# Splitting values into half-precision pairs straight from PSUM, and a reordered first batch

**Trace summary.** How to read it: one execution, slowest core, us unless ns; L and a number is a source line. 1 busy time by engine, 2 the same in 40 slices (tenths; PEclk the granted TensorE clock), 3 DMA queues, 4 the chain that set the end, 5 groups by cost and what they waited for, 6 DMA issues and landing times.

```text
span 2218.2 us, 33797 instructions
## 1 busy us (share of the span) xinstructions
PE 2065.1 (93%) x12965; PEld 1296.2 (58%) x13076; DVE 1682.2 (76%) x3213; ACT 840.7 (38%) x1470; POOL 597.3 (27%) x494
## 2 busy tenths in 40 slices
PE   6539999999999999999999999999999999999998
PEld 5416465574746556474756657475665747565564
DVE  5976786878777788878778787877878787786863
ACT  3314344343434334343433434343443434344341
POOL 3204132241313223231313324131332413132230
PEclk9759999999999999999999999999999999999999
DMA  6111021120302112120212212021211203121021
GB/s 214 56 47 57 30 82 53 39 87 20 102 22 88 47 54 81 27 93 15 91 43 67 67 29 96 10 96 39 72 63 29 96 10 101 34 81 53 20 67 39
DMA packets 68904, 134.02 MB, mean 60 GB/s; under 512 B 8453, under 2 KB 12165, under 8 KB 68741
## 3 DMA queue, kind: packets, MB, share of 16 engines
q1 hardware_dynamic: 66102, 129.22, 18.1%
q10 hardware_dynamic: 2640, 2.62, 0.4%
HBM read 114.58 MB, written 17.24 MB: 59 GB/s over the span
## 4 chain that ended last, share of the span: by engine, by line
PE 54%; DVE 29%; issue 7%; ACT 4%; another core or an unknown queue 1%; POOL 1%; DVEq 0%; ACTq 0%
PE ps L1556 23%; PE ps L1404 18%; DVE mix L1118 13%; PE ps L1504 7%; PE ps L1461 2%; DVE seq_hi L1159 2%; PE ps L1489 1%; DVE c2f L1250 1%; DVE h_lo L1094 1%; DVE c2f L1265 1%; DVE E L1290 1%; DVE LT L1290 1%; DVE xc_lo L1279 1%; PE ps L1430 1%
## 5 line engine op out<-in xcount | busy, mean ns | idle before, releaser
L1556 PE MATMUL ps<-seq_hi,w_hi 128*128 128x256 f16 x1856 | 507.7, 274 | 24.1 <-DVE seq_lo L1161 18.0
L1556 PE MATMUL ps<-seq_lo,w_hi 128*128 128x256 f16 x1856 | 507.2, 273 | 0.0
L1556 PE MATMUL ps<-seq_hi,w_lo 128*128 128x256 f16 x1856 | 506.6, 273 | 0.0
L879 POOL TENSOR_TENSOR a_lo<-E,a_hi 128x512 f16<-128x512 f32 x256 | 331.3, 1296 | 586.4 <-ACT a_hi L954 586.4
L1212 DVE SCALAR_TENSOR_TENSOR E<-E,adj 128x512 f32<-128x512 f32 x256 | 203.3, 804 | 247.7 <-ACT E L945 247.7
L945 ACT ACTIVATE E<-ps,nsq 128x512 f32<-128x512 f32 x256 | 176.0, 687 | 390.8 <-POOL a_lo L879 270.9
L1556 PEld LDWEIGHTS ps<-seq_lo,w_hi 128*128 128x128 f16 x1856 | 181.7, 98 | 65.0 <-issue 0.3
L1556 PEld LDWEIGHTS ps<-seq_hi,w_hi 128*128 128x128 f16 x1856 | 181.1, 98 | 56.7 <-issue 9.5
L886 POOL TENSOR_TENSOR a_hi<-h_hi,a_lo 128x512 f32<-128x512 f16 x32 | 46.7, 1477 | 619.0 <-ACT a_lo L1030 619.0
L1556 PEld LDWEIGHTS ps<-seq_hi,w_lo 128*128 128x128 f16 x1856 | 181.2, 98 | 23.4
L873 POOL TENSOR_TENSOR m_lo<-mf,m_hi 128x256 f16<-128x256 f32 x128 | 115.8, 918 | 292.8 <-ACT m_hi L932 291.6
(11 more groups left out here) (199 smaller groups left out, 3790.7 us busy)
## 6 DMA issues: line engine op xcount, KB each, us to landing
adj<-in_adj_t SPq DMA_DIRECT2D x256, 256.0 KB, 2.9
xrow<-in_x SPq DMA_DIRECT2D x16, 512.0 KB
tr<-in_x SPq DMA_DIRECT2D x32, 256.0 KB, 3.1
out<-c2f SPq DMA_DIRECT2D x32, 256.0 KB, 2.3
out<-tr SPq DMA_DIRECT2D x32, 256.0 KB, 2.2
xrow<-in_x SPq DMA_DIRECT2D x16, 484.0 KB
c2f<-in_x SPq DMA_DIRECT2D x32, 242.0 KB
w_raw<-in_weights SPq DMA_DIRECT2D x8, 512.0 KB, 4.5
```

Of the source, the lines that this page charges most:

```text
L879: nc.gpsimd.tensor_tensor(a_lo[:, j % T], E[:, j % 2], a_hi[:, j % T], ALU.subtract).then_inc(pool_alo, 1)
L1556: ins = nc.tensor.matmul(ps[:, group, at:at + V], w[:, col:col + P], v[:, k, row, shift:shift + V], start=(first_one and i == 0), stop=(la ...
```

**Starting point.**

| what | value |
|---|---|
| time, median of 3 | 2220.55 us (2219.41 to 2221.5) |
| the profiled execution | 2219.98 us, span of its records 2218.2 us |
| PE busy | 2065.1 us, 93% |
| DVE busy | 1682.2 us, 76% |
| ACT busy | 840.7 us, 38% |
| POOL busy | 597.3 us, 27% |
| mean granted TensorE clock | 0.98 |

**Reference program.**

```python
h  = relu(layernorm(x))
xc = h.T                                             # per batch: 256 x 1024
y  = relu(bn1(conv1d(xc, conv1_w, pad=0)))           # 1 tap
y  = bn2(conv1d(y, conv2_w, pad=8))                  # 17 taps
x_conv = relu(y + xc).T
s    = h @ w_se.T + b_se                             # 3 columns
dist = sq[:, :, None] + sq[:, None, :] - 2 * s @ s.T # sq = sum(s * s)
A    = exp(-dist) * adj
msg  = relu(h @ w_msg.T + b_msg)
x_nmp = A @ msg
gi = concat([x_conv, x_nmp]) @ w_ih.T + b_ih
gh = h @ w_hh.T + b_hh
r, z = sigmoid(gi_r + gh_r), sigmoid(gi_z + gh_z)
n    = tanh(gi_n + r * gh_n)
x    = x + (1 - z) * n + z * h
```

**Change tried.**

- Splits: ACT writes `h_hi` and `n_hi` as float16 straight from PSUM, and also `xc_hi`; DVE makes `h_lo` and `n_lo` in one instruction from PSUM and the high part. The twelve float16 copies of a batch on DVE are gone, four float16 copies (`xc_hi`) are added on ACT. The PSUM banks are now free when the low parts are done, so PE waits for `h_done` and `n_done` where it waited for `act_h` and `act_nmp`.
- Evaluation: of each half's fifteen linear combinations, four go from part 0 to part 1, so that for the second half the message's first two tiles come ahead of them.
- First batch: the new rows go from `acc` straight to `xrow` as well as to DRAM; `norm_apply` signals after each half of the tiles and the transposes wait by halves; the products of input half k=0 at the first places of all groups come ahead of those of k=1; messages, stacks and distances sit at later steps.

```diff
 # sync, first block
                     sp.wait_ge(xnew_ready, 1)
+                    sp.dma_start(xrow[0:ROWS // FOUR, 0:FOUR, :], acc[0:ROWS, 0, :]).then_inc(x_in, 16)
                     for j in range(PER):
                         ...
-                    sp.wait_ge(xnew_stored, 16 * PER)
-                    load_new(sp, 0)
 # ACT: hidden
                     act.wait_ge(pe_h, 4 * b + i + 1)
-                    wait(act, n_done, 4 * (b - 1) + i + 1)
-                    nc.scalar.activation(evacuated(i), by_phase(ps[:, BANK_H[i], :]), ACT.Relu).then_inc(act_h, 1)
+                    wait(act, g_dlo, 4 * (b - 1))
+                    nc.scalar.activation(h_hi[:, b % 2, c, (i % 2) * HALF:(i % 2 + 1) * HALF], ps[:, BANK_H[i], :], ACT.Relu).then_inc(act_h, 1)
 # ACT: conv2_relu, behind its two relus
+                    for r in range(H):
+                        act.wait_ge(act_xc, 4 * b + 2 * m + r + 1)
+                        nc.scalar.activation(xc_hi[:, m, r * HALF:(r + 1) * HALF], c2f[:, r], ACT.Copy).then_inc(xc_hi_done, 1)
 # ACT: body
                     act.wait_ge(pe_piece, PIECES * b + (h + 1) * T)
-                    act.wait_ge(sum_done, C * (b + 1))
-                    nc.scalar.activation(evacuated(i), by_phase(ps[:, BANK_NMP[h][d], :]), ACT.Copy, scale=1.0 / ASCALE).then_inc(act_nmp, 1)
+                    if i == 0:
+                        act.wait_ge(pe_dist, PIECES * (b + 1))
+                    nc.scalar.activation(n_hi[h][:, d * HALF:(d + 1) * HALF], ps[:, BANK_NMP[h][d], :], ACT.Copy, scale=1.0 / ASCALE).then_inc(act_nmp, 1)
 # DVE: norm_apply
-                for t in range(T):
+                for n, t in enumerate((0, 4, 1, 5, 2, 6, 3, 7)):
                     ...
-                ins.then_inc(ln_xn, 1)
+                    if n in (3, 7):
+                        ins.then_inc(ln_xn, 1)
 # DVE: hidden
-                    nc.vector.tensor_copy(by_phase(h_hi[:, p, c, cut]), evacuated(i)).then_inc(h_hi_done, 1)
-                    dve.wait_ge(h_hi_done, 4 * b + i + 1)
-                    nc.vector.tensor_tensor(by_phase(h_lo[:, p, c, cut]), evacuated(i), by_phase(h_hi[:, p, c, cut]), ALU.subtract).then_inc(h_done, 1)
+                    nc.vector.scalar_tensor_tensor(h_lo[:, p, c, cut], ps[:, BANK_H[i], :], 0.0, h_hi[:, p, c, cut],
+                                                   ALU.max, ALU.subtract).then_inc(h_done, 1)
 # DVE: split_conv2
-                        dve.wait_ge(act_xc, i + 1)
-                        nc.vector.tensor_copy(xc_hi[:, m, cut], c2f[:, r]).then_inc(xc_hi_done, 1)
 # DVE: split_nmp
-                    nc.vector.tensor_copy(by_phase(n_hi[h][:, cols]), evacuated(i)).then_inc(n_hi_done, 1)
-                    dve.wait_ge(n_hi_done, 4 * b + i + 1)
-                    nc.vector.tensor_tensor(by_phase(n_lo[h][:, cols]), evacuated(i), by_phase(n_hi[h][:, cols]), ALU.subtract).then_inc(n_done, 1)
+                    nc.vector.scalar_tensor_tensor(n_lo[h][:, cols], ps[:, BANK_NMP[h][d], :], 1.0 / ASCALE, n_hi[h][:, cols],
+                                                   ALU.mult, ALU.subtract).then_inc(n_done, 1)
 # PE: transposed
-                pe.wait_ge(ln_xn, b + 1)
                 ...
                 for h in range(H):
                     i = 2 * c + h
+                    pe.wait_ge(ln_xn, 2 * b + h + 1)
 # PE: body, places of the other work between the products
                 if first(b):
                     for t in range(T):
-                        between[(0, 8 + 2 * t)] = [lambda t=t: message(0, 0, (t,))]
-                between[(0, 26 if first(b) else 6)] = [stacks]
+                        between[(0, 30 + 2 * t)] = [lambda t=t: message(0, 0, (t,))]
+                between[(0, 46 if first(b) else 6)] = [stacks]
                 for t in range(T):
-                    between.setdefault((0, 28 + 4 * t if first(b) else 13 + 6 * t), []).append(lambda t=t: distances(t))
+                    between.setdefault((0, 50 + t if first(b) else 13 + 6 * t), []).append(lambda t=t: distances(t))
 # PE: body, order of the products
+                    if first(b) and m == 0:
+                        for group in range(len(GROUPED)):
+                            place_free(m, group)
+                        order = [(group, 0, k) for k in range(C) for group in range(len(GROUPED))] + \
+                            [(group, 1, k) for group in range(len(GROUPED)) for k in range(C)]
+                    else:
+                        order = [(group, place, k) for group in range(len(GROUPED)) for place in range(2) for k in range(C)]
 # PE: body, ahead of the gates HN and R
-                    pe.wait_ge(act_h, 4 * b + 6)
+                    pe.wait_ge(h_done, 4 * b + 6)
                 gate(BANK_HN[0], 2 * D, [(from_h, None)], pe_hn)
                 ...
-                    pe.wait_ge(act_h, 4 * (b + 2))
+                    pe.wait_ge(h_done, 4 * (b + 2))
                 gate(BANK_R[0], 0, [(from_h, None), (from_c, conv), (from_n, passed)], pe_r)
```

More of the change, by code:

```diff
@@ L175, in load_rest @@
             sp.dma_start(xrow[:, FOUR:2 * FOUR, :], x[b, HALF:N, :].rearrange("(p r) d -> p r d", r=FOUR)).then_inc(x_rest, 16)
+        acc = keep("acc", [P, Q, D], F32)
         with ExitStack() as l0:
@@ L216, in build @@
             r2 = aggregated[:, 0:2 * Q * D].rearrange("p (s q d) -> p s q d", s=2, q=Q)
-            acc = sb("acc", [P, Q, D])
             def raw(j):
@@ L721, in build @@
         ln_xn = sem("ln_xn")
-        h_hi_done = sem("h_hi_done")
         h_done = sem("h_done")
@@ L735, in build @@
         xc_done = sem("xc_done")
-        n_hi_done = sem("n_hi_done")
         n_done = sem("n_done")
@@ L855, in _ @@
                 load_adj(0, j)
+            sp.wait_ge(xnew_stored, 16 * PER)
             batches(sp, body)
@@ L917, in first_conv @@
                     act.wait_ge(pe_conv1, 4 * b + i + 1)
-                    act.wait_ge(h_done, 4 * b + i + 1)
+                    wait(act, sum_done, C * (b - 1) + m + 1)
                     nc.scalar.activation(evacuated(i), by_phase(ps[:, BANK_CONV1[i], :]), ACT.Relu, bias=bn_shift[:, m:m + 1],
@@ L921, in first_conv @@
                     if i == 2 * m:
-                        wait(act, sum_done, C * (b - 1) + m + 1)
                         nc.scalar.activation(evac[:, m, 4, 0:V], ps[:, BANK_CONV1[i], 0:V], ACT.Relu, bias=bn_shift[:, m:m + 1],
@@ L1131, in evaluate @@
                     combine(rows_at(6, 1), x[:, 2:4, now], 1.0, x[:, 0:2, later], ALU.subtract)
[L1132 to L1137, removed]
-                    return
+                    return
+                combine(rows_at(0, 1), mid, -4.25, high, ALU.add)
+                combine(rows_at(2, 1), mid, -1.25, high, ALU.add)
+                after(2)
+                combine(rows_at(6, 1), rows_at(6, 1), 5.25, rows_at(4, 1), ALU.add)
+                after(3)
+                combine(rows_at(0, 1), low, 1.0, rows_at(0, 1), ALU.add)
                 after(4)
@@ L1437, in first_conv @@
                     pe.wait_ge(h_done, 4 * (b + 1))
-                    wait(pe, act_nmp, 4 * b)
+                    wait(pe, n_done, 4 * b)
                 else:
@@ L1535, in place_free, with product @@
                         pe.wait_ge(c2_step, summed(b, 0, {MINUS: 2, HALVES: 8, ENDS: STEPS}[group]))
+                def product(m, group, place, k, step):
+                    name, at = GROUPED[group][place], place * V
+                    taps = taps_of(name)
+                    for a, tap in enumerate(taps):
+                        if m == 0:
+                            pe.wait_ge(sum_done, C * b + k + 1)
+                        row = POINTS.index(name)
+                        if tap is None:
+                            col, shift = OFF_E0 + k * D + m * P, 0
+                        else:
+                            n, shift = tap
+                            col = OFF_TAPS + (NP * k + n) * BLOCK + shift * D + m * P
+                        first_one, last_one = k == 0 and a == 0, k == C - 1 and a == len(taps) - 1
+                        for i, (w, v) in enumerate(((w_hi, seq_hi), (w_hi, seq_lo), (w_lo, seq_hi))):
+                            ins = nc.tensor.matmul(ps[:, group, at:at + V], w[:, col:col + P], v[:, k, row, shift:shift + V],
+                                                   start=(first_one and i == 0), stop=(last_one and i == 2))
+                        if last_one and place == 1:
+                            ins.then_inc(pe_c2, 1)
+                        for f in between.pop((m, step), ()):
+                            f()
+                        step += 1
+                    return step
@@ L1537, in body @@
                 for m in range(C):
                     step = 0
[L1539 to L1562, removed]
@@ L1563, in body @@
+                    for group, place, k in order:
+                        if (place, k) == (0, 0):
+                            place_free(m, group)
```

(3 more changed lines are left out.)

**Forecast.** The prediction took PE as nearly always busy after the first stretch, its waits deciding the time. It summed 21 us at batch boundaries and 3 us for the opening to 24 us less: 2197 us, range 2187 to 2208.

**Outcome.** The edit saved 1.6% of the run time.

The changed kernel took 2184.77 us (median of 4, 2184.12 to 2185.51) where the kernel before took 2219.98 us in the same series. The ratio is 0.9842, 95% interval 0.9831 to 0.9854: 35 us less. The profiled execution has a span of 2183.6 us, 34.6 less than before.

The account below looks back on a forecast made before the run.

Parts of the forecast that it names:

- The wait for the transposed rows goes: At each of 15 batch boundaries, PE's wait for the copy of the transposed rows mostly goes: 1.4 us each, 21 us.
- eight subtractions for eight pairs: DVE's hi and lo work at a boundary: eight subtractions take 5.5 us where eight copy-and-subtraction pairs took 8.9.
- The message wait stays: PE's wait for message results at batch boundaries, 26.4 us in all, stays; the new evaluation order gains nothing.
- 3 us for the opening: Whole opening including the first batch: transposes by halves, early k=0 products and later distances together gain 3 us.
- about 1.5 us forecast: First batch: transposes by halves hide under half of the normalization's 4.17 us, gaining about 1.5 us.
- eight distances in a row: First batch: after messages and distances move back, eight successive distances wait for exponentials; no separate size given.
- near 184: First batch: the first distance comes near 184 us instead of 185.26.
- Moving the rows directly gives nothing: First batch: new rows going directly gain nothing, since DVE is still splitting weights when they land.
- The rival of 2227 us: At each boundary, ACT's four added copies put DVE's low parts 2 us behind PE's arrival: about 2227 us; slower had 0.04.

**Why the prediction was right in its direction and wrong in its size.**

The prediction was 2197 us, with 2187 to 2208 as its range; the kernel took 2184.8 us. The forecast gain of 24 us was 21 for a wait at each batch boundary, nothing for a second one, and 3 for the opening. The 35 us measured are about 23 for the first wait in the later batches, 11 for the second, and close to nothing for all up to the end of the first batch. All periods below run from one batch's evaluation to the next, and were read from the traces:

| kernel | time, us | a later batch, us | first batch, us |
|---|---|---|---|
| before | 2220.0 | 128.00 | 120.0 |
| the change | 2184.8 | 125.55 | 121.4 |
| the change, evaluation ordered as before | 2196.0 | 126.35 | 121.6 |
| the change, first batch ordered as before | 2178.6 | 125.56 | 116.1 |
| before, with a buffer of its own for the transposed rows | 2193.7 | 126.35 | 116.8 |
| the same, and the evaluation's new order | 2181.6 | 125.55 | 116.3 |

**The main cause.** In every batch ACT had to stop with the next batch's transposed rows ready in PSUM, because it copied them into the same buffer out of which DVE was still splitting A·msg: 2.10 us of ACT, 1.48 us of PE ahead of the gate R, which needs the rows' PSUM banks. Writing the high part straight from PSUM does away with that buffer. A separate buffer alone, with DVE's copies all in place and DVE as busy as ever (1682.7 us), took the kernel from 2220.9 us in its series to 2193.7 us and the period from 128.00 to 126.35. The second cause is the evaluation's order: 0.80 us a batch. Both edits alone, with no split from PSUM, give the changed kernel's period of 125.55 us, and 2181.6 us.

**The wait for the transposed rows goes, 1.4 us each, 21 us.** Right in place, a little small in size, and for a reason that was only half right. The period lost 1.65 us by it (14 times, 23 us): 1.48 us of idle time, and about 0.16 us because successive matmuls overlap and a stop loses that overlap. The first batch became 3.2 us shorter too. The prediction put the gain down to the copies leaving DVE's queue (eight subtractions for eight pairs). The run with the buffer alone shows that they need not leave: the change takes 87 us from DVE's busy time, and between batches PE, which sets the pace there, gets none of it beyond what the freed buffer gives. Whether the shorter queue would have done it too, with the buffer still shared, was not run.

**The message wait stays; the new order moves work without shortening it.** This is the step that failed, and the one that put the time below the range: a term of 11 us was put at nothing. The stretch of DVE from the first combination to the end of the second half's `seq_lo` went from 28.22 to 27.43 us, and PE's waits for message results from 26.4 to 17.5 us. With the evaluation's old order put back alone the kernel took 2196.0 us, 11.2 us more (14 periods of 0.80). The prediction counted the instructions of the stretch with fixed lengths. But an evaluation's combination, which reads two operands from SBUF, takes 1.65 us when it meets a subtraction of POOL and 0.68 by itself, while a message tile, which reads PSUM and one SBUF operand, takes 0.41 us in either case. The new order puts the two tiles beside POOL's second subtraction. The Trainium skill's page "SBUF — State Buffer", section "Who interferes with whom", states that rule: a VectorE instruction with two SBUF inputs contends with a GpSimd instruction that reads SBUF, one with at most one SBUF input does not, outside the two-port modes. The durations here agree: 1.65 us against 0.68, and 0.41 in either case. The same page of the Trainium skill, section "Summary: rules for kernel authors", also says that the second one to issue blocks until the first finishes. The rows agree with that too. With the old order the ends alternate: a combination at 399.72 us, POOL's first subtraction at 400.75, a combination at 401.30, POOL's second subtraction at 402.32, a combination at 402.87. Each of POOL's ends 1.0 us behind the combination ahead of it, and each of DVE's 0.55 us behind the subtraction, so the two engines took turns.

**What that is worth is set by the next wait.** With POOL held until the evaluation was over, the stretch shrank further, to 25.99 us, and the kernel did not gain (2183.4 us, period 125.55): POOL's work fell on DVE's next instructions, 2.71 us for two that took 1.28, and PE waited 1.14 us, as long as before, one message pair later.

**3 us for the opening.** This step failed as well, and the sum hides it. In the two traces the first evaluation began 1.7 us earlier and the first batch took 1.4 us longer, which leaves 0.2 us. The part ahead of the first evaluation did what was said of it: from the statistics' start to the first evaluation the kernel took 19.9 us where it took 22.0 (18.5 to 20.1 in the four traces with this opening, 22.0 to 22.2 in the three without), against about 1.5 us forecast. The rest did not. The prediction saw that eight distances in a row would wait for exponentials and put no price on it: PE waits 6.8 us there, against 1.8 before, and the last of the eight starts at 198.7 us, with the old order at 194.8. The first came at 186.4 us by the view of the chain in which it was 185.3 before, not near 184. With the first batch's old order put back alone the kernel took 2178.6 us, 6.2 us less, and the first batch 116.1 us instead of 121.4. So the products that ran beside the second evaluation paid nothing by the time the batch ended: the new order costs 5.3 us there, and the 3.2 us from the freed buffer hide most of that. The two misses pull in opposite directions, and that is luck: without this loss the prediction would have been off by 18 us instead of 12.

**Moving the rows directly gives nothing.** Not run by itself. The statistics start at 117.75 us in the changed kernel and at 117.33 before, in both 0.32 us behind DVE's last weight split, so no gain shows, and the reason that was given fits.

**The rival of 2227 us** (DVE's low parts come 2 us behind PE's arrival at gate HN) did not occur: the first two low parts end at 368.5 us and gate HN starts at 369.7. At gate R the margin is small: the last low part ends at 372.16 us and the gate starts at 372.30.

**What to carry to other kernels.**

When a wait chain runs through a queue of another engine's work, ask first what is handed over there: here a second staging buffer gives what rewriting all the splits gives. A stretch bound by the vector engine is not the sum of fixed durations where GpSimd runs beside it; put instructions that read PSUM into GpSimd's busy time, look at single instructions and not at the mean of a merged row, and check which wait comes next before counting the gain. Moving independent products ahead pays only if what they push back is not what the next stage waits for.

**What the runs showed of the hardware.**

A DVE combination of two SBUF operands (128x514, float32) took 0.68 us by itself, and 1.65 us when it began beside a POOL subtraction that was running; it then ended 0.55 us after that subtraction did. POOL's subtraction (128x512, two SBUF operands) took 1.16 us with nothing of that kind on DVE, and 1.39 to 1.62 us beside the combinations, where it ended 1.0 us after the combination that had been running. In the run with POOL held, the second of its subtractions took 1.16 us, and DVE's subtraction that began 0.07 us behind it took 1.64 us: the one that began first was not slowed. DVE's subtraction of a float16 high part from a float32 PSUM source took 0.69 us, as long as the one from SBUF that it replaced; ACT's float16 write from PSUM took 0.54 us (two in 1.09 us), as its float32 write did. A matmul of 512 columns lasted 0.38 us in the trace while the next began 0.22 us behind it, and a wait of 1.48 us between two of them lengthened the batch by 1.65 us.
